# Output projection, router and scatter of a batch moved into the attention of the next two batches

## The chip, the cores and the metric

The kernel runs on one core of a Trainium2 chip. The metric is the time of one execution on the device, in microseconds (us). Engines: TensorE (PE; its weight loads are PEld), VectorE (DVE), ScalarE (ACT), GpSimd (POOL) and SyncE (SP), which here only issues transfers. Each engine runs its own instructions in order and waits on semaphores.

## The reference

The inputs are x (32 batches, 100 rows, 256 columns) and a context (32 batches, 1444 rows, 256 columns) with a mask. Everything is float32.

```python
# hs = layernorm(x); at = context
q, k, v = proj(hs, Wq, bq), proj(at, Wk, bk), proj(at, Wv, bv)      # 16 heads of 16
scores = clip(einsum('bhsd,bhtd->bhst', q, k) / 4, -50, 50)          # masked: -50
probs = softmax(scores); probs = probs / (probs.sum(-1) + 1e-8)
ctx = einsum('bhst,bhtd->bhsd', probs, v)
delta = clip(residual_scale, 0, 0.3) * (ctx @ Wo.T + bo)
x1 = x + tanh(g_xattn) * (layernorm(delta) * ln_gamma + ln_beta)
n = layernorm(x1)
logits = n @ router_w.T                                              # 8 experts
expert, weight = argmax(logits), softmax(top 2 of logits)[0]
out = x1 + tanh(g_ffn) * weight * (silu(n @ gate_w[expert]) * (n @ up_w[expert])) @ down_w[expert]   # hidden width 176
```

## The kernel before

**Head.** The 3200 rows of x lie in SBUF as 25 tiles of 128 rows (x_all). They are normalised, transposed and projected to queries, which stay in SBUF in transposed form (qc).

**Attention.** A batch has 4 chunks of 361 keys, a chunk has 3 units of 120 or 121 keys, so a batch has 12 units. For each unit TensorE forms the scores of all 16 heads (scores, L1153 to L1169), ScalarE takes the exponential with mask (expo, L988), VectorE clips it (clip, L682) and TensorE weighs the values (weigh_values, L1171 to L1190). The values have a 17th column of ones, so that sums of the exponentials come out beside the contexts. Keys and values of chunk g+1 are projected while chunk g is attended: keys behind the scores of a chunk's first unit (project_keys, two tiles), values behind those of the second (project_values, three tiles), and behind those of the third three units are weighed. Key and value projections use float32 split into a high and a low part: VectorE splits the incoming chunk (L662 and L667), and three matmuls stand for one. Key tiles and value tiles share two banks of PSUM, so that a projection waits until the previous tile has been taken out. ScalarE takes out keys (L976), VectorE values (value_tile, L675, one tile at a time). The contexts of half a batch gather in a bank of PSUM; ScalarE copies the first half over the batch's queries in qc (keep_ctx, L996), VectorE adds the second half (add_ctx, L689). POOL builds the masked queries of the next batch once the last scores of this one are done (build_q, L492). SP loads chunks, two ahead, and zeroes a part of the scratch rec_d in each batch (L431). Batches 1 to 30 run in a loop of the engines, the first and the last stand outside it.

**Output stage.** After all attention, 25 tiles of 128 rows pass through a pipeline of 11 steps (tile_steps, L354): ScalarE stages the contexts (L1020), TensorE transposes them (L1229), VectorE divides by the sums (L748 to L766), TensorE transposes (L1236), projects (L1246) and adds the bias by a matmul with the identity (L1247), ScalarE scales (L1030), VectorE takes moments (L773, L780), POOL the power -0.5 (roots, L537 and L540), VectorE forms the first residual (L784, L792) and its moments (L798, L805), again POOL the root, VectorE normalises (L810), TensorE transposes (L1253) and forms the logits (L1260). Beside it the expert weights are loaded in 16 pieces through a ring of four buffers (L443), copied to the high part by ScalarE (L1044), and their low part is formed by POOL (L546).

**Routing.** Then, for all rows at once, VectorE finds the first maximum, the second one and the weight, TensorE forms the rank of each row within its expert by matmuls with a triangle and with ones (L1276 to L1279), and POOL scatters the 25 tiles of rows of 260 columns (row, two columns of its normalisation, weight, token number) to the expert's region in rec_d (L561). VectorE makes a table of the tiles (L887 to L900); SP and PE read it into registers, 16 entries at a time (L450, L1322).

**Experts.** 32 tiles of 128 sorted rows are loaded (L456), normalised by ScalarE (L1062), pass gate, up and down projection with the weights of their expert, and are scattered to the output (L572).

## Time and profile before

| what | value |
|---|---|
| runs | 1517.83, 1520.41, 1521.73 us |
| median | 1520.41 us |
| the profiled execution: its own time | 1521.49 us |
| its span, first to last instruction | 1519.7 us |
| mean granted TensorE clock | 0.967 |
| busy in the span: PE, PEld | 1405.8, 1208.2 us (93%, 79%) |
| DVE, ACT, POOL | 878.7, 893.4, 202.7 us (58%, 59%, 13%) |

The busy time of PE comes from modelled ends of pipelined matmuls. The span of 1519.7 us is what rows and timelines count from; the 1.8 us around it belong to the execution's time and not to any row.

### The profile page before, as it was taken

The numbers are of one execution on the slowest core, as the hardware profiler recorded it, in microseconds if no ns is written. First come the engines' busy times: TensorE is split into PE (matmuls) and PEld (weight loads), VectorE is DVE, ScalarE is ACT, GpSimd is POOL, SyncE is SP. The second block draws the span as 40 slices with busy tenths as digits, with TensorE's granted clock in tenths as the row PEclk, the third lists the DMA queues.
The fourth block names the chain that finished last, engine by engine and source line by source line (L and its number), as shares of the span: only waits on it lengthen the run. The fifth ranks groups of instructions, "written<-read, shape, count | busy, mean of one in ns | idle before, by whom it ended". The sixth has DMA issues, their size and how long they took to land.

```text
span 1519.7 us, 57013 instructions
## 1 busy us (share of the span) xinstructions
PE 1405.8 (93%) x23414; PEld 1208.2 (79%) x23414; DVE 878.7 (58%) x1691; ACT 893.4 (59%) x941; POOL 202.7 (13%) x285
## 2 busy tenths in 40 slices
PE   4999999999999999999999999999999997882387
PEld 4888888888888888888888888888888886671387
DVE  7555555555555555555555555555555555994155
ACT  2566666666666666666666666666666665650254
POOL 3500000000000000000000000000000000555345
PEclk9999999999999999999999999999999998995599
DMA  4122222222222222222222222222222211101232
GB/s 153 55 66 65 63 63 63 63 63 63 63 63 63 63 63 63 63 63 63 63 63 63 63 63 63 63 63 63 63 63 63 63 30 40 53 26 46 81 96 66
DMA packets 62751, 97.05 MB, mean 64 GB/s; under 512 B 5830, under 2 KB 43185, under 8 KB 62706
## 3 DMA queue, kind: packets, MB, share of 16 engines
q1 hardware_dynamic: 58386, 89.05, 19.4%
q0 software_dynamic: 2736, 6.61, 1.2%
q10 hardware_dynamic: 1584, 0.80, 0.2%
q8 instruction: 27, 0.44, 0.1%
q14 instruction: 18, 0.15, 0.0%
HBM read 60.95 MB, written 36.41 MB: 64 GB/s over the span
## 4 chain that ended last, share of the span: by engine, by line
PE 87%; DVE 5%; issue 3%; POOL 2%; SPq 1%; DMA 1%; ACT 1%; DVEq 0%; POOLq 0%; ACTq 0%
PE ps L1095 44%; PE ps L1167 22%; PE ps L1186 18%; POOL rec_d L561 2%; DVE xn L810 1%; DMA mask_i<-mask_t 1%; PE ps L1290 1%; PE ps L1307 0%; DVE st_d L773 0%; ACT ex L988 0%; DVE hst_p L616 0%; SPq L419 0%; SPq L408 0%; DVE x_all L792 0%; SPq L450 0%
## 5 line engine op out<-in xcount | busy, mean ns | idle before, releaser
L988 ACT ACTIVATE ex<-ps,m_bias,m_scale 120x1600 f32<-120x1600 f32 (+1 forms) x384 | 648.2, 1688 | 446.0 <-PE ps L1167 446.0
L682 DVE TENSOR_SCALAR ex<-ex 120x1600 f32<-120x1600 f32 (+1 forms) x384 | 380.2, 990 | 348.5 <-ACT ex L988 348.5
L1167 PE MATMUL ps<-qbd,kt 32*121 32x200 f32 (+1 forms) x6144 | 365.9, 352 | 3.2 <-ACT ex L988 2.4
L1095 PE MATMUL ps<-wv_p,at_p 128*120 128x256 f32 (+1 forms) x2304 | 327.7, 291 | 0.0
L1095 PEld LDWEIGHTS ps<-wv_p,at_p 128*120 128x120 f32 (+1 forms) x2304 | 284.5, 182 | 47.2 <-ACT kt L976 31.2
L1167 PEld LDWEIGHTS ps<-qbd,kt 32*121 32x121 f32 (+1 forms) x6144 | 245.1, 177 | 74.0 <-ACT ex L988 47.0
L1186 PE MATMUL ps<-ex,v_sb 121*17 121x100 f32 (+1 forms) x12288 | 289.9, 250 | 2.1 <-DVE ex L682 2.0
L1095 PE MATMUL ps<-at_p,wk_p 128*128 128x362 f32 x1536 | 289.2, 337 | 0.0
L1186 PEld LDWEIGHTS ps<-ex,v_sb 121*17 121x17 f32 (+1 forms) x12288 | 259.2, 97 | 34.4 <-DVE ex L682 27.0
L1095 PEld LDWEIGHTS ps<-at_p,wk_p 128*128 128x128 f32 x1536 | 250.7, 189 | 31.5 <-issue 31.5
L675 DVE TENSOR_TENSOR v_sb<-ps,bv_sb 120x256 f32<-120x256 f32 (+1 forms) x384 | 162.0, 422 | 181.9 <-PE ps L1095 181.9
L492 POOL TENSOR_TENSOR qbd<-qc,head_mask 128x200 f32<-128x200 f32 x64 | 53.1, 849 | 1128.9 <-PE ps L1167 1128.9
L976 ACT ACTIVATE kt<-ps,bk_sb 128x362 f32<-128x362 f32 x256 | 129.1, 557 | 2.3 <-PE ps L1095 2.3
L667 DVE TENSOR_TENSOR at_p<-at_raw,at_p 128x722 fp32r<-128x722 f32 x128 | 116.0, 906 | 0.1
L662 DVE CAST at_p<-at_raw 128x722 fp32r<-128x722 f32 x128 | 69.0, 539 | 0.0
L1290 PE MATMUL ps<-ident,xsn 128*128 128x128 f32 x64 | 13.8, 302 | 49.9 <-ACT xsn L1062 45.3
L1290 PEld LDWEIGHTS ps<-ident,xsn 128*128 128x128 f32 x64 | 8.5, 153 | 50.6 <-ACT xsn L1062 45.7
L1062 ACT ACTIVATE xsn<-recs 128x256 f32<-128x256 f32 x32 | 19.3, 604 | 44.3 <-DMA recs<-rec_d 44.3
L905 DVE TENSOR_TENSOR xs_p<-ps,xs_p 128x256 fp32r<-128x256 f32 x32 | 13.6, 425 | 50.4 <-ACT xs_p L1069 47.3
L1095 PE MATMUL ps<-w_gu,xs_p 128*128 x192 | 42.5, 360 | 0.0
L572 POOL DMA_INDIRECT out<-y_out,dest x32 | 33.7, 1053 | 43.6 <-POOL dest L566 22.4
L1095 PE MATMUL ps<-hst_p,wq_p 128*128 128x320 f32 x120 | 23.2, 351 | 12.2 <-DVE hst_p L616 12.2
(153 smaller groups left out, 784.5 us busy)
## 6 DMA issues: line engine op xcount, KB each, us to landing
at_raw<-ctx_t SPq DMA_DIRECT2D x128, 361.0 KB, 3.0
rec_d<-zeros SPq DMA_DIRECT2D x31, 910.0 KB, 5.9
recs<-rec_d SPq DMA_DIRECT2D x32, 130.0 KB, 2.1
x_all<-x SPq DMA_DIRECT2D x5, 640.0 KB, 10.7
w_in<-w_ffn SPq DMA_DIRECT2D x8, 352.0 KB, 3.1
out<-y_out,dest POOLq DMA_INDIRECT x32, 2.5
rec_d<-x_all,slot_u POOLq DMA_INDIRECT x25, 2.5
w_in<-w_ffn SPq DMA_DIRECT2D x8, 48.0 KB, 1.9
```

The lines of the kernel that those rows point to most:

```text
L492: nc.gpsimd.tensor_tensor(qbd[:, m], q.unsqueeze(1).to_broadcast([P, HR, S]), head_mask[:], ALU.mult).then_inc(q_built, 1)
L572: nc.gpsimd.indirect_dma_start(out, bass.IndirectOffsetOnAxis(dest[:, j:j + 1], 0), y_out[:, j % NY], None, bounds_check=TOK - 1, oob_is_e ...
L662: dve.tensor_copy(at_p[:, s, 0, :, 0:CHUNK], at_raw[:, s]).then_inc(at_split, 1)
L667: dve.tensor_tensor(at_p[:, s, 1, :, 0:CHUNK], at_raw[:, s], at_p[:, s, 0, :, 0:CHUNK].bitcast(F32), ALU.subtract).then_inc(at_split, 1)
L675: dve.tensor_tensor(v_sb[0:n, c % NV, t, :, 0:HD], vps(t)[0:n].rearrange("p (h d) -> p h d", h=H), bv_sb[0:n].rearrange("p (h d) -> p h d" ...
L682: dve.tensor_scalar(e, e, EXP_LO, EXP_HI, ALU.max, ALU.min).then_inc(clipped, 1)
L976: ac.activation(kt[:, c % 2, m], kps(m), ACT.Identity, bias=bk_sb[:, m:m + 1]).then_inc(k_ready, 1)
L988: ac.activation(ex[0:n, u % NE], sps[0:n], ACT.Exp, bias=column(m_bias, n, t, g), scale=column(m_scale, n, t, g)).then_inc(exped, 1)
L1095: last = pe.matmul(dst, lhs(a, k), rhs(b, k), start=q == 0, stop=q == len(todo) - 1)
L1167: last = pe.matmul(sps[0:n, i, m * HR * S:(m + 1) * HR * S], kt[rows, c % 2, m, o:o + n], qbd[rows, m].rearrange("p h s -> p (h s)"), star ...
L1186: last = pe.matmul(ctx_ps(half)[32 * j:32 * j + VW, s * S:(s + 1) * S], v_sb[0:n, c % NV, t, h, :], ex[0:n, u % NE, i, col:col + S], start ...
L1290: last = pe.transpose(xst_ps(j % 2)[:, kc * P:(kc + 1) * P], xsn[:, j % 2, kc * P:(kc + 1) * P], ident[:])
```

## The change

Each batch gets its output projection, residual, router, ranks and scatter while the two next batches are attended. While batch b is attended, the one before it (p = b-1) goes as far as its projected delta, and the one before that (q = b-2) from the residual to the scatter. In detail:

- Contexts go to a buffer of their own (cb), not over the queries. VectorE transposes them in blocks of 32 x 32, divides by the sums, and transposes back in blocks; with the rows of Wo loaded in the matching order, that is the layout that the projection wants. TensorE's transposes L1229 and L1236 and the bias matmul L1247 go; VectorE adds the bias as it takes out the delta.
- The residual scale is folded into gamma and into the variance. The batch's rows of x are loaded again by SP (x_in), and beta is added to them by POOL.
- Choice, second best, weight and slot are found for one batch of 100 rows; a running count (earlier) takes the place of the count over all tiles. The scatter writes 100 rows, 32 times. A region of rec_d is 32 tiles in place of 26.
- The first two value tiles of a chunk lie in one bank and are taken out by one instruction; the units have 120, 120 and 121 keys. The small results of the side work lie in the free half of the other bank; TensorE waits for the last value tile before the second key tile, and for both key tiles before the third value tile.
- The expert weights are loaded right behind the queries' projection, into the place of the low part, and POOL alone splits them: eight pieces ahead of the masked queries of batch 1, eight behind.
- After the last batch, the same steps run once for the last batch and for the one before it, woven together; the table follows.

The diff, cut to its core:

```diff
+            def batch_loads(b):                        # SP
+                zero_rows(b)
                 for c in range(CPB):
                     sp.wait_ge(at_split, b * 2 * CPB + 2 * (c - 1))
                     load_chunk(b, c)
+                    if c == 1 and not (isinstance(b, int) and b < 3):
+                        load_rows(b - 2)
...
+            route_constants()                          # POOL
+            clear_weights()
+            pool.wait_ge(route_consts, 14)
+            split_weights(range(0, SPLITS // 2))
+            pool.wait_ge(scored, UPB)
+            build_q(1)
+            pool.wait_ge(gates_applied, 3)
+            add_beta(0)
+            add_beta(B - 1)
+            split_weights(range(SPLITS // 2, SPLITS))
+            with pool.Fori(2, B) as b:
                 pool.wait_ge(scored, b * UPB)
                 build_q(b)
+                follow(b - 2)        # root_of_delta, root_of_x1, keep_token, scatter
+                add_beta(b - 1)
...
+            def split_weights(some):
+                pool.wait_ge(w_loaded, 16 * NWLOAD)
+                for k in some:
+                    hi, lo = piece(k)
+                    nc.gpsimd.tensor_copy(hi, lo.bitcast(F32)).then_inc(w_hi, 1)
+                    pool.wait_ge(w_hi, k + 1)
+                    nc.gpsimd.tensor_tensor(lo, lo.bitcast(F32), hi.bitcast(F32), ALU.subtract).then_inc(w_lo, 1)
...
+            def value_pair(g, c):                      # VectorE
+                dve.wait_ge(v_projected, g * NKT + 2)
...
+                dve.tensor_tensor(v_sb[0:n, c % NV, 0:2, :, 0:HD],
+                                  ps[0:n, 0, 0:2 * D].rearrange("p (t h d) -> p t h d", t=2, h=H),
...
+            def turn_ctx(p):
+                dve.wait_ge(ctx_saved, p + 1)
+                dve.transpose(ct[:].rearrange("p g n -> p (g n)"), cb[:].rearrange("p g n -> p (g n)")
+                              ).then_inc(ctx_turned, 1)
...
                     if v == 0 and after_next:
                         split_hi(g + 2, c)
                     if v == 2 and after_next:
                         split_lo(g + 2, c)
+                    if q is not None:
+                        if u == 0:
+                            centre_delta(q)
+                            first_residual(q)
+                        if u == 1:
+                            moments_of_x1(q)
+                        if u == 2:
+                            keep_affine(q)
+                        if u == 7:
+                            dve.wait_ge(k_ready, (g + 1) * KC + KC)
+                            keep_logits(q, small)
+                            choose_expert(q)
+                        if u == 8:
+                            second_best(q)
+                        if u == 9:
+                            weigh(q)
+                        if u == 10:
+                            if more:
+                                dve.wait_ge(k_ready, (g + 1) * KC + KC)
+                            find_slots(q, small)
+                    if p is not None:
+                        if u == 3:
+                            add_ctx(p)
+                        if u == 4:
+                            turn_ctx(p)
+                        if u == 5:
+                            denominators(p)
+                        if u == 6:
+                            scale_ctx(p)
+                            turn_back(p)
+                    if v == 1 and more:
+                        value_pair(g + 1, c + 1)
+                    if u == UPB - 1 and p is not None:
+                        moments_of_delta(p)
                     clip(b * UPB + u, u)
                     if v == 1 and more:
+                        value_last(g + 1, c + 1)
+                    if u == UPB - 2 and p is not None:
+                        keep_delta(p)
...
+                    if q is not None:                  # ScalarE, behind the exponential of unit u
+                        if u == 2:
+                            norm_x1(q)
+                        if u == 5:
+                            ac.wait_ge(v_ready, (g + 2) * NKT)
+                            keep_xn(q, ps[:, 1, SIDE:SIDE + KC * S])
+                        if u == 8:
+                            exp_gap(q)
...
                     scores(b, u, g)                    # TensorE
+                    if v == 0:
+                        if more:
+                            project_keys(g + 1, c + 1, 0)
+                        if not (isinstance(b, int) and b == 0 and u == 0):
+                            pe.wait_ge(v_ready, (g + 1) * NKT)
+                        if u == 0 and p is not None and q is not None:
+                            pe.wait_ge(delta_ready, q + 1)
+                        if u == 6 and q is not None:
+                            logits(q, small)
+                        if u == 9 and q is not None:
+                            rank(q, small)
+                        if more:
+                            project_keys(g + 1, c + 1, 1)
+                    if v == 1:
+                        if more:
+                            project_values(g + 1, c + 1, 0)
+                            project_values(g + 1, c + 1, 1)
+                            pe.wait_ge(k_ready, (g + 1) * KC + KC)
+                        if u == 4 and q is not None:
+                            transpose_xn(q, ps[:, 1, SIDE:SIDE + KC * S])
+                        if u == 7 and q is not None:
+                            pe.wait_ge(logits_kept, q + 1)
+                        if u == 10 and q is not None:
+                            pe.wait_ge(rank_read, q + 1)
+                        if u == 10 and p is not None:
+                            project_ctx(p, ps[0:S, 1, SIDE:SIDE + D])
+                        if more:
+                            project_values(g + 1, c + 1, 2)
```

The new small functions, in words: keep_logits copies 8 columns; choose_expert is six linked operations on 8 columns (add to the running count, maximum, compare, first index, minimum, equal), second_best three, weigh three, find_slots four; keep_affine writes two columns of the row's record; denominators are three operations on 16 columns a row, scale_ctx two on half the contexts each. logits and rank are two matmuls with 8 columns each, transpose_xn two transposes of 100 x 128, project_ctx two matmuls of 256 columns.

## Rows read from the trace of the kernel before

**Rows 1.** The page, the chain that ended last: share of the span by engine.

```profile
PE 87%; DVE 5%; issue 3%; POOL 2%; SPq 1%; DMA 1%; ACT 1%; DVEq 0%; POOLq 0%; ACTq 0%
```

**Rows 2.** Busy time by stage: stretch, length, each engine (instructions), clock, DMA share, GB/s.

```profile
600.80:639.00 38.20, 38.19 (x705) 32.50 (x701) 21.80 (x33) 24.24 (x22) 1.67 (x2) 1.00 0.20 63
1281.10:1378.20 97.10, 76.11 (x450) 64.84 (x450) 87.74 (x353) 52.20 (x116) 50.89 (x70) 0.90 0.16 46
```

**Rows 3.** Timeline around the end of attention and routing: start, duration, engine, operation.

```profile
1280.54 0.57 DVE L689 TENSOR_TENSOR qc<-ps,qc 128x400 f32<-128x400 f32 x1 [1.12 <-PE ps L1186]
...
1282.03 3.47 DVE L828 MEMSET w_db<- 128x4096 f32 x1 [0.92 <-DVE qc L689]
...
1386.54 0.35 DVE L887 TENSOR_TENSOR full_at<-ps,full_at 1x200 f32<-1x200 f32 x1
...
1389.84 0.25 DVE L900 CAST tab<-tab_f 1x64 int32<-1x64 f32 x1
...
1428.84 0.60 ACT L1062 ACTIVATE xsn<-recs 128x256 f32<-128x256 f32 x1 [44.32 <-DMA recs<-rec_d]
```

**Rows 4.** Timeline of one chunk in attention, TensorE and VectorE.

```profile
605.00 0.95 PE L1167 MATMUL ps<-qbd,kt 32*120 32x200 f32 x16
...
608.01 0.98 DVE L682 TENSOR_SCALAR ex<-ex 120x1600 f32<-120x1600 f32 x1
...
608.37 0.95 PE L1167 MATMUL ps<-qbd,kt 32*120 32x200 f32 x16
...
609.25 2.26 PE L1186 MATMUL ps<-ex,v_sb 120*17 120x100 f32 x96
...
611.44 0.95 PE L1167 MATMUL ps<-qbd,kt 32*121 32x200 f32 x16
```

**Rows 5.** Groups of instructions, output stage to first expert row: count, busy us, mean ns.

```profile
L540 POOL TENSOR_TENSOR mv<-var_eps,minus_half 128x2 f32<-128x2 f32 x23 | 16.1, 701 | 1.8
...
L773 DVE BATCH_NORM_STATS2 st_d<-dlt 128x6 f32<-128x256 f32 x25 | 10.3, 412 | 2.9 <-ACT dlt L1030 2.9
...
L818 DVE COPY lg<-ps 128x8 f32<-128x8 f32 x25 | 3.6, 145 | 4.2 <-PE ps L1260 4.2
```

**Rows 6.** Line 561, the scatters: duration ns min/median/max, first and last start.

```profile
L561 POOL DMA_INDIRECT rec_d<-x_all,slot_u x25: 956/960/1225, 1387.6 to 1418.2; - x25
...
DMA to landing us min/median/max: 2.4/2.5/2.8
```

**Rows 7.** Timeline of TensorE in the output stage.

```profile
1309.90 0.44 PE L1253 MATMUL ps<-ident,xn 128*128 128x128 f32 x2 [0.91 <-DVE xn L810]
1310.17 0.60 PE L1229 MATMUL ps<-ident,stg 128*128 128x128 f32 x4
1310.61 1.03 PE L1246 MATMUL ps<-wo_sb,ctxt 128*128 128x256 f32 x4
1311.47 0.59 PE L1247 MATMUL ps<-bo_sb,ident 128*128 128x256 f32 x2
1311.91 0.51 PE L1260 MATMUL ps<-rw_sb,xts 128*128 128x8 f32 x4
```

**Rows 8.** Timeline of a batch border: POOL's queries, TensorE's next scores.

```profile
628.62 1.67 POOL L492 TENSOR_TENSOR qbd<-qc,head_mask 128x200 f32<-128x200 f32 x2 [36.55 <-PE ps L1167]
...
630.61 0.64 PEld L1167 LDWEIGHTS ps<-qbd,kt 32*121 32x121 f32 x16 [0.24 <-issue]
```

**Rows 9.** Lines 443 and 546, loads and splits of the expert weights: duration ns.

```profile
L443 SPq DMA_DIRECT2D w_in<-w_ffn x33: 310/422/597, 1281.1 to 1360.7; - x33
...
L546 POOL TENSOR_TENSOR w_gu<-w_in,w_gu x8: 1668/1908/1923, 1289.9 to 1333.6; 128x704 fp32r<-128x704 f32 x8
```

**Rows 10.** Timeline of the output stage: a POOL subtraction and VectorE's residual beside it.

```profile
1294.76 1.67 POOL L546 TENSOR_TENSOR w_gu<-w_in,w_gu 128x704 fp32r<-128x704 f32 x1 [1.19 <-ACT w_gu L1044]
1294.79 1.92 DVE L792 SCALAR_TENSOR_TENSOR x_all<-zed,mv,x_all 128x256 f32<-128x256 f32 x1
```

**Rows 11.** Line 792, the residual: duration ns min/median/max.

```profile
L792 DVE SCALAR_TENSOR_TENSOR x_all<-zed,mv,x_all x25: 439/443/1933, 1294.8 to 1369.8; 128x256 f32<-128x256 f32 x25
```

More of the change, by code:

```diff
@@ L396, in sources, with last_one, rows_of, x_of @@
             return found
-        def landed(k):
-            return 16 * sum(len(sources(q)) for q in range(k % WRING, k + 1, WRING))
-        def piece_of_step(t, slot):
-            if slot != FIRST_PIECE % 2:
-                return None
-            return (t - FIRST_PIECE) // 2
+        NWLOAD = sum(len(sources(k)) for k in range(SPLITS))
+        def last_one(p):
+            return 1 if isinstance(p, int) and p == B - 1 else 0
+        def rows_of(p):
+            return rec[0:S, last_one(p)]
+        def x_of(p):
+            return x_in[0:S, last_one(p)]
         @block.sync
@@ L935, in _ @@
         def _(ac):
[L937 removed]
+            for dst, src in ((bq_twin, bq), (bk_sb, bk), (rw_sb, router)):
                 ac.dma_start(dst[:], src).then_inc(params_loaded, 16)
@@ L1039, in split_high @@
-            def split_high(k):
-                ac.wait_ge(w_loaded[k % WRING], landed(k))
-                if k == NGU:
-                    ac.wait_ge(pad_set, 1)
-                src, (hi, _) = ring(k)
-                ac.copy(hi, src).then_inc(w_hi, 1)
-            def step(t, slot):
-                for behind, work in ((0, stage), (4, scaled_delta), (2, transposed_ctx), (8, transposed_xn)):
-                    if exists(t - behind):
-                        work(t - behind, (slot - behind) % 2)
-                k = piece_of_step(t, slot)
-                if k is not None and 0 <= k < SPLITS:
-                    split_high(k)
@@ L1277, in _ @@
-            pe.matmul(rank, ones[:], before[:, 1].rearrange("p n e -> p (n e)"), start=False, stop=True
-                      ).then_inc(ranked, 1)
-            pe.matmul(ps[:, 1, 0:E], ones[:], upto[:, NBLK], start=True, stop=True).then_inc(ranked, 1)
+            pe.wait_ge(wo_loaded, 16 * G * HR)
+            attend(0, None, None, False)
+            attend(1, 0, None, False)
+            pe.wait_ge(side_set, 3)
+            pe.wait_ge(route_consts, 14)
+            with pe.Fori(2, B - 1) as b:
+                attend(b, b - 1, b - 2, False)
@@ L1281, in _ @@
+            pe.wait_ge(rank_read, q + 1)
+            rank(p, ps[0:S, 6, 0:E])
+            pe.wait_ge(counted, 1)
+            pe.matmul(ps[0:S, 7, 0:E], ones[0:S, 0:S], r_a[0:S], start=True, stop=True).then_inc(totals_done, 1)
             pe.wait_ge(w_lo, SPLITS)
-            pe.wait_ge(pad_set, 2)
+            pe.wait_ge(pad_set, 1)
             pe.wait_ge(tab_ready, 1)
```

797 lines of the change are left out of this document (411 added, 386 removed).

## The prediction

> **What bounds the kernel now.** I read the chain of waits first: it runs through TensorE for 87% of the span [rows 1]. The busy times by stage split the rest [rows 2]. In a batch of attention (38.2 us) TensorE is busy 38.19 us, VectorE 21.80, ScalarE 24.24. The output stage that follows is 97.1 us in which VectorE has 87.74 us of work. The experts are the last 90.9 us, from 1428.84. Between the two lie routing, 25 scatters and the load of the table: from the last addition of contexts, at 1280.54, to the first row normalised for an expert, at 1428.84, pass 148.3 us [rows 3]. That stretch is what the change can remove; attention is what it can lengthen.
>
> The timeline of one chunk shows how attention is held [rows 4]. Scores start at 605.00, 608.37 and 611.44: slots of 3.37 and 3.07 us, and one more of 3.1 with the key matmuls, filled with score, value and weighing matmuls back to back. Four chunks of three slots are the 38.2 us. Nothing on TensorE is free here, so each matmul that is added costs its own time. VectorE is free for 16.4 us in a batch, and late work on it is forgiven: the second clip of the chunk starts at 608.01 and ends at 609.0, and what needs it is the third of three weighings that start at 609.25 and take 2.19 us, so it is due at 609.25 + 2/3 x 2.19 = 610.7. That is 1.7 us of slack.
>
> **The change, part by part, against the profiled execution (1521.5 us, its span 1519.7; the median of the runs is 1520.4, so 1.1 is taken off at the end).**
>
> *The end.* The stage for 25 tiles goes; 30 of 32 batches are already scattered when attention ends. What remains is one chain for the last batch with the one before woven in. From the last addition of contexts I count, with 0.15 us for an operation of some columns and 0.41 for one of 256, 0.70 for a power on POOL [rows 5] and 0.05 for a handoff: block transpose, three denominators, two scalings, transpose back 2.6; projection on TensorE 1.4; delta, its moments, the root and the residual 3.2, plus 1.7 for the same of the batch before on the in-order VectorE; moments and root of the new row 1.8; affine columns, ScalarE's normalisation, two transposes, copy and router 3.2; choice 1.4, second best 0.6, ranks and slots 2, weight 0.6. That is 18.5. The table is the same eleven operations as before, 1386.54 to 1390.09, 3.6 us. After it the order of before stands: the last scatter started at 1418.2 and had landed 2.5 us later [rows 6], SP then read the table and loaded the first rows, and ScalarE started at 1428.84: 8.1 us from landing. The last scatter now lands before the table is done, so it hides. Sum 18.5 + 3.6 + 8.1 = 30.2, say 31. **Gain 148.3 - 31 = 117 us**, between 103 (each handoff three times as long, TensorE at half its clock) and 122. The experts run as before; their clock starts low in both, since TensorE idles ahead of them in both.
>
> *TensorE in each batch.* Added are two projection matmuls, two transposes, two router matmuls and two rank matmuls. From start to start in the output stage: projection 1310.61 to 1311.47, 0.86; transposes 1309.90 to 1310.17, 0.27; router at most its busy 0.51, taken as 0.4; ranks have the router's shape, 0.4 [rows 7]. Sum 1.93. The bias matmul of before (L1247) goes to VectorE. Each of the four groups also brings a boundary at which the weight load may stand for 0.24 us, as the second row of [rows 8] shows in brackets; part is in the pitches above already, so the bounds are 1.93 and 2.9, and I take 2.3. **Cost 31 x 0.86 + 30 x 1.07 + 30 x 0.4 = 71 us**, 57 to 92. Below 57 too, if giving the first two value tiles one wait less gains 0.1 us a chunk, 12 in all.
>
> *VectorE in each batch.* About 33 operations come in: 12 wide ones near 0.41 [rows 5], the block transpose of 512 columns, and some 20 small ones of 0.15 to 0.2. With handoffs this is about 9.5 us; pairing the value tiles returns about 0.15 a chunk. VectorE goes from 21.8 to about 31 in 40.5. The trace shows no block transpose: from below 0.41 (half its columns), from above 2 us (four times that for twice the columns and a slower operation); I take 0.7. It stands in the fifth unit ahead of the paired eviction, where 2 us would put the clip 1.3 late, still inside the 1.7 of slack. The choice (eight linked operations, 1.6 us) starts when the second key tile is out and ends as the second value tile is projected. The residual in the batch's first unit waits for a root that POOL forms only behind the masked queries, near 1.9 us into the unit at the earliest; behind it on VectorE stands that unit's clip, due some 7 us in. Nothing is paid; if the slack goes, what is late next is the eviction of the last value tile, for which TensorE now waits before the second key tile.
>
> *ScalarE* gets a normalisation (0.6), a copy (0.4) and one small exponent, each behind the third exponential of a chunk, where TensorE weighs and ScalarE stands idle over 1 us. Nothing is paid. *SP* gets one 100 KB load a batch behind the second chunk, and zeroing for a few more rows; DMA is at 0.20 in a batch [rows 2]. Nothing. The seven further small loads on ScalarE's queue at the start are issued ahead of its first copy, which waits for TensorE anyway; 0 to 1 us.
>
> *POOL at the batch border.* POOL now does, in this order, roots and token column, scatter, beta, and only then the masked queries of the next batch. At the border of before it built them in 1.67 us from 628.62, and TensorE began the next scores at 630.61 [rows 8]. The scatter waits for the slots of the eleventh unit. With T the start of that unit's scores, slots are out near T + 1.8, the scatter (25 started within 30.6 us, so 1.3 each [rows 6]) ends at 3.1, beta at 4.6, the scores of the last unit are done at 5.3, queries at 7.0, and TensorE asks for them at 7.45. Covered by 0.4 us only.
>
> *The expert weights.* They are loaded and split during the first two batches, 16 pieces. Attention begins near 1280.5 - 32 x 38.2 = 58, batch 1 near 96, and the queries that POOL's clearing waits for are stored some 5 us before attention. VectorE's clearing of the same tile took 3.47 us [rows 3]; with 4 for POOL's, SP starts at 57. It issues 33 loads at 0.42 us [rows 9]; with gaps and landing the weights are in at about 76. POOL then needs for the first eight pieces a copy (not in the trace: from above a subtraction's time, from below half of it) and a subtraction of 1.67 to 1.92 [rows 9] each: 20 to 31 us, to 96 to 107, before it builds the queries of batch 1, due at 96. TensorE stands once for 2 to 20 us; I take 8. While POOL subtracts, a VectorE operation can stand still: beside POOL's piece at 1294.76 the residual took 1.92 us [rows 10], where its median is 0.44 [rows 11]. That is in the 20.
>
> The same pair of rows weighs on every batch: POOL's operations and VectorE's exclude each other for whole operations, and the scatter now runs beside the clips of 0.98 us [rows 4]. All 25 scatters of before ran while VectorE had almost nothing to do, so no row tests it; taking none of it for the sum, I carry it as rival (c). By the Trainium skill, page "SBUF — State Buffer", section "SBUF: two separate sides", a transfer issued from POOL has its descriptors written through the port pair that such a VectorE operation holds; the section after it gives 620 ns alone and about 3100 beside a copy. That would be, as an estimate from the page, up to 2.5 us a batch, and a sum higher by up to 75.
>
> **Sum.** 1521.5 - 117 + 71 + 8 - 1.1 = **1482 us**.
>
> **The rivals.**
> (a) *Cheap groups*, chance 0.20: the boundaries vanish in the pipeline and the paired tiles give back some: 1520.4 - 119 + 57 + 2 = 1460. For it, starts in the output stage follow each other closely; against it, every wait in attention shows its 0.24.
> (b) *VectorE late*, 0.14: linked operations inside the loop cost more than 0.05 a handoff and push the value evictions past TensorE's new wait. At 1 us a batch: 1482 + 30 = 1512. The 16.4 free microseconds speak against it.
> (c) *POOL late, the slower end*, 0.10: scatter, beta and queries do not fit ahead of the border. If the slots come 0.6 us later, and beta and queries each wait for one VectorE operation of 0.4 to 1 us, queries are ready at T + 9.1 in place of 7.45: 1.65 x 30 = 50, so 1532. For it: [rows 10]; against it: the residual's median of 0.44, so a hit is the exception. The skill's page named above would put its delay in the same place. It decides above about 1.3 us a batch, where the 39 us of gain are used up.
> (d) *A long first stand*, 0.06: the splits take 20 us more than TensorE can wait out, 1494.
> That it does something else than it says has no chance that I can see: the code replaces every step of the stage.
>
> **How the numbers follow.** The forecast has 0.50. A measurement of this kernel tells about 0.3%, 4.5 us, from no change. Cases (a), (d) and the forecast lie on the faster side; (b) nearly all; (c) on the slower: 0.86 faster, 0.04 same, 0.10 slower. The range reaches from below (a), 1450 with the 12 us of the paired tiles in full, through the upper bounds of forecast and (b), to 1518, and leaves out (c).
>
> **What would show it.** The stretch from the last addition of contexts to the first normalised row near 31 us. A batch of attention near 40.5 us, with TensorE at 1.00 of its time and no releaser on VectorE or POOL. POOL's masked queries ending before the next scores. The first scores of batch 1 some 8 us late, once. A batch over 41.5 us, with idle time ahead of L1167 of a new batch put down to POOL, would be (c); idle time ahead of the key matmuls put down to the value eviction would be (b).

## The result, and the profile after

The changed kernel takes 1445.45 us (median, 1444.57 to 1445.49), the one before beside it 1520.88 (1517.83 to 1521.73): a ratio of 0.9506, 95% interval 0.949 to 0.9523. The forecast was 1482 with a range from 1450: the direction was right, the size was 36.5 us too careful. The profiled span went from 1519.7 to 1442.8 us, 76.9 less, at a mean granted clock of 0.978.

The page, engines' busy time and the chain that ended last (for [rows 1]):

```profile
PE 1368.4 (95%) x23408; PEld 1189.5 (82%) x23408; DVE 998.1 (69%) x2236; ACT 874.6 (61%) x920; POOL 323.4 (22%) x424
...
PE 90%; POOL 2%; SPq 2%; DVE 2%; issue 1%; DMA 1%; ACT 1%; POOLq 0%; DVEq 0%; ACTq 0%
```

**The end.** The timeline from the last addition of contexts to the first row normalised for an expert (for [rows 3]):

```profile
1323.67 0.57 DVE L750 TENSOR_TENSOR cb<-ps,cb 128x400 f32<-128x400 f32 x1 [1.00 <-PE ps L1289]
...
1326.85 2.00 PE L1315 MATMUL ps<-wo_sb,nt 128*100 128x256 f32 x4 [3.25 <-DVE nt L783]
...
1342.04 0.99 POOL L579 DMA_INDIRECT rec_d<-rec,slot_u  x1 [3.25 <-DVE rec L865]
...
1344.32 0.18 DVE L1011 CAST tab<-tab_f 1x64 int32<-1x64 f32 x1
...
1352.46 0.60 ACT L1167 ACTIVATE xsn<-recs 128x256 f32<-128x256 f32 x1 [12.71 <-DMA recs<-rec_d]
```

These 148.3 us are now 1352.46 - 1323.67 = 28.8: 119.5 less. The experts after them take 90.3 in place of 90.9. The last operation of the table ends 20.8 us after the start of the last addition, where the forecast's two terms gave 22.1.

**A batch.** Busy time by stage, one batch of attention and then the end, in columns of stretch, length, each engine, clock, DMA share and GB/s (for [rows 2]):

```profile
617.00:656.17 39.17, 39.16 (x710) 33.81 (x711) 28.02 (x63) 25.30 (x24) 6.80 (x10) 1.00 0.23 69
1323.67:1352.46 28.79, 6.78 (x26) 4.87 (x26) 15.70 (x70) 2.19 (x6) 5.00 (x10) 0.53 0.06 16
```

From first scores to first scores (616.87 to 656.17 below) a batch lasts 39.3 us, not the 40.5 foretold, and TensorE still fills all of it. VectorE has 28.0 us of work in it. At the end TensorE runs at a granted clock of 0.53 on the mean, near its 1.2 GHz level, so that the projection, 1.03 us in attention, takes 2.00.

The timeline of TensorE through that batch shows what fills it. The first rows are a chunk without new work and its value slot; the others are the four new groups and the first scores of each chunk (for [rows 4, 7]):

```profile
616.87 0.95 PE L1270 MATMUL ps<-qbd,kt 32*120 32x200 f32 x16
...
620.86 2.40 PE L1200 MATMUL ps<-wv_p,at_p 128*120 128x256 f32 x18
623.18 0.95 PE L1270 MATMUL ps<-qbd,kt 32*121 32x200 f32 x16
...
626.25 0.95 PE L1270 MATMUL ps<-qbd,kt 32*120 32x200 f32 x16
...
631.71 0.34 PE L1298 MATMUL ps<-ident,xn 100*128 100x100 f32 x2
...
635.77 0.95 PE L1270 MATMUL ps<-qbd,kt 32*120 32x200 f32 x16
...
637.76 0.44 PE L1304 MATMUL ps<-rw_sb,xts 128*100 128x8 f32 x4
...
645.52 0.95 PE L1270 MATMUL ps<-qbd,kt 32*120 32x200 f32 x16
...
647.50 0.26 PE L1309 MATMUL ps<-choice,tri 100*100 100x8 f32 x2
...
648.96 0.95 PE L1270 MATMUL ps<-qbd,kt 32*120 32x200 f32 x16
...
651.35 1.03 PE L1315 MATMUL ps<-wo_sb,nt 128*100 128x256 f32 x4
```

Three things are read from such starts. A value slot goes from 620.86 to 623.18: 2.32 us; before, it was 605.88 to 608.37, 2.49 (the row of its start stands with the first experiment). A chunk without new work takes 9.4 us (616.87 to 626.25). The chunk with the router takes 645.52 - 635.77 = 9.75, the one with ranks and projection 10.65. By comparing slot with slot, the groups come to 0.17 (transposes), 0.39 (router), 0.37 (ranks) and 0.86 (projection): 1.79 us a batch. Against them stand four value slots 0.17 shorter, 0.7 together.

**The first stand.** POOL splits the first weights, and TensorE waits for the queries of batch 1; timelines of POOL and TensorE, then busy time by stage just behind the stand (for [rows 9, 10]):

```profile
76.64 1.61 POOL L544 CAST w_gu<-w_gu 128x704 fp32r<-128x704 f32 x1 [19.57 <-DMA w_db<-w_ffn]
...
101.65 1.83 POOL L546 TENSOR_TENSOR w_gu<-w_gu 128x704 fp32r<-128x704 f32 x1
103.44 1.16 POOL L508 TENSOR_TENSOR qbd<-qc,head_mask 128x200 f32<-128x200 f32 x2
```

```profile
86.11 0.88 PE L1289 MATMUL ps<-ex,v_sb 120*17 120x100 f32 x32 [1.16 <-DVE ex L744]
87.61 0.88 PE L1289 MATMUL ps<-ex,v_sb 120*17 120x100 f32 x32 [0.62 <-DVE ex L744]
...
104.75 1.70 PE L1270 MATMUL ps<-qbd,kt 32*120 32x200 f32 x16 [6.32 <-POOL qbd L508]
```

```profile
106.00:109.00 3.00, 3.00 (x17) 2.62 (x10) 0.69 (x1) 2.09 (x2) 2.84 (x4) 0.50 0.00 0
109.00:112.00 3.00, 3.00 (x28) 2.44 (x27) 0.30 (x1) 1.41 (x3) 2.92 (x3) 0.82 0.00 0
```

Eight pieces, each a copy and a subtraction, last from 76.6 to 103.5, and the scores of batch 1 start at 104.75, 8.6 us later than in the trace of before (96.12). The stand on POOL's queries is 6.3 of them. The other 2.3 were lost in batch 0, where VectorE was late beside the pieces: 1.16 and 0.62 on two clips, and 0.55 on the split of a chunk. TensorE has idled, and its granted clock is at 0.50, the 1.2 GHz level, until about 109: the first scores and keys (104.75 to 110.21) take 2.4 us more than in other batches.

**The border.** Timeline of the last slot before the next batch (for [rows 8]), then line 579, the scatters (for [rows 6]):

```profile
651.41 1.10 POOL L579 DMA_INDIRECT rec_d<-rec,slot_u  x1 [28.91 <-DVE slot_u L875]
...
652.33 1.02 DVE L744 TENSOR_SCALAR ex<-ex 120x1600 f32<-120x1600 f32 x1
652.55 1.39 POOL L551 TENSOR_TENSOR x_in<-x_in,bet 100x256 f32<-100x256 f32 x1
...
654.20 1.69 POOL L508 TENSOR_TENSOR qbd<-qc,head_mask 128x200 f32<-128x200 f32 x2 [0.26 <-PE ps L1270]
...
656.16 0.64 PEld L1270 LDWEIGHTS ps<-qbd,kt 32*120 32x120 f32 x16 [0.24 <-POOL qbd L508]
```

```profile
L579 POOL DMA_INDIRECT rec_d<-rec,slot_u x32: 988/1098/1308, 180.1 to 1342.0; - x32
...
DMA to landing us min/median/max: 2.7/2.8/3.0
```

The queries are ready at 655.9 and TensorE takes them at 656.16, with the 0.24 that a wait shows at every such place: POOL is just in time. With T = 648.96, the start of the eleventh unit's scores, the scatter starts at T + 2.45, where the forecast had the slots out at 1.8. It ends at 3.55 (forecast 3.1) and the bias column at 4.98 (4.6). The queries then wait for the scores of the last unit in any case, and are ready at 6.93 (7.0).

### The profile page after: what moved, and what is told of

It is laid out like the page before. It is cut to its first block, busy times and chain, and to the rows that moved or that the text cites. A ratio compares the mean times of both kernels' runs of the same rounds, so it can differ in the third digit from the quotient of the medians.

```text
span 1442.8 us, 58400 instructions
## 1 busy us (share of the span) xinstructions
PE 1368.4 (95%) x23408; PEld 1189.5 (82%) x23408; DVE 998.1 (69%) x2236; ACT 874.6 (61%) x920; POOL 323.4 (22%) x424
## 4 chain that ended last, share of the span: by engine, by line
PE 90%; POOL 2%; SPq 2%; DVE 2%; issue 1%; DMA 1%; ACT 1%; POOLq 0%; DVEq 0%; ACTq 0%
PE ps L1200 44%; PE ps L1270 23%; PE ps L1289 19%; PE ps L1315 2%; POOL w_gu L546 1%; SPq L445 1%; POOL w_gu L544 1%; PE ps L1304 1%; PE ps L1399 1%; DMA mask_i<-mask_t 1%; PE ps L1416 1%; DVE hst_p L663 0%; SPq L410 0%; PE ps L1298 0%; SPq L399 0%
## 5 line engine op out<-in xcount | busy, mean ns | idle before, releaser
L1270 PE MATMUL ps<-qbd,kt 32*120 32x200 f32 (+1 forms) x6144 | 366.6, 353 | 7.8 <-POOL qbd L508 6.3
L1270 PEld LDWEIGHTS ps<-qbd,kt 32*120 32x120 f32 (+1 forms) x6144 | 245.6, 178 | 78.9 <-ACT ex L1104 30.9
L1289 PE MATMUL ps<-ex,v_sb 120*17 120x100 f32 x12288 | 289.9, 250 | 3.8 <-DVE ex L744 3.8
L1289 PEld LDWEIGHTS ps<-ex,v_sb 120*17 120x17 f32 x12288 | 258.8, 98 | 36.2 <-issue 30.9
L579 POOL DMA_INDIRECT rec_d<-rec,slot_u x32 | 35.2, 1099 | 873.7 <-DVE slot_u L875 808.7
L725 DVE TENSOR_TENSOR v_sb<-ps,bv_sb 120x512 f32<-120x512 f32 x128 | 88.6, 692 | 156.2 <-PE ps L1200 152.8
L737 DVE TENSOR_TENSOR v_sb<-ps,bv_sb 121x256 f32<-121x256 f32 x128 | 53.1, 415 | 0.0
L551 POOL TENSOR_TENSOR x_in<-x_in,bet 100x256 f32<-100x256 f32 x32 | 42.5, 1328 | 1.1
L1315 PE MATMUL ps<-wo_sb,nt 128*100 128x256 f32 x128 | 33.9, 389 | 3.4 <-DVE nt L783 3.3
L556 POOL TENSOR_SCALAR wide_d<-mv_d,rsc,eps_ln 100x1 f32<-100x1 f32 x32 | 36.0, 1124 | 1.4 <-DVE mv_d L795 1.4
```

What stands on the lines that cost most here:

```text
L725: dve.tensor_tensor(v_sb[0:n, c % NV, 0:2, :, 0:HD], ps[0:n, 0, 0:2 * D].rearrange("p (t h d) -> p t h d", t=2, h=H), bv_sb[0:n].rearrange ...
L737: dve.tensor_tensor(v_sb[0:n, c % NV, t, :, 0:HD], vps(t)[0:n].rearrange("p (h d) -> p h d", h=H), bv_sb[0:n].rearrange("p (h d) -> p h d" ...
L1270: last = pe.matmul(sps[0:n, i, m * HR * S:(m + 1) * HR * S], kt[rows, c % 2, m, o:o + n], qbd[rows, m].rearrange("p h s -> p (h s)"), star ...
L1289: last = pe.matmul(ctx_ps(half)[32 * j:32 * j + VW, s * S:(s + 1) * S], v_sb[0:n, c % NV, t, h, :], ex[0:n, u % NE, i, col:col + S], start ...
L1315: last = pe.matmul(dst, nt[:, m, 0:S], wo_sb[:, m], start=m == 0, stop=m == KC - 1)
```

## The experiments

Every kernel is compared with the kernel before. Where the edit is made in the changed kernel, its 1445.5 us are what to compare with.

**Pairing alone** (in the kernel before: the order of key lengths, one bank and one instruction for two value tiles, one wait of TensorE less; the waits of the key tiles follow the new banks). The core of the edit:

```diff
-KEYS = [121, 120, 120]
+KEYS = [120, 120, 121]
...
-            return ps[:, t % KC, 0:D]
+            return ps[:, t // 2, t % 2 * D:(t % 2 + 1) * D]
...
-                if t < KC:
-                    pe.wait_ge(k_ready, g * KC + t + 1)
-                else:
-                    pe.wait_ge(v_ready, g * NKT + 1)
+                if t != 1:
+                    pe.wait_ge(k_ready, g * KC + 1 + t // 2)
```

> The kernel before with the change of the value tiles alone: the first two in one bank, taken out by one instruction, the third in the other bank. Theory W (a tile's eviction was waited for): the value projections of a chunk fall from 2.49 us to 2.33, as in the changed kernel; 0.16 x 4 in each batch, 20 us over 32 batches, so 1500 us. Rival G (the boundaries of the added groups are cheap and the pairing gives nothing): 1520 us and 2.49.

Measured: 1497.85 us, ratio 0.9853 (0.9836 to 0.9869), 22.8 us less than the kernel before beside it (1520.6). The key slots stay within 0.03 us of what they were. The value slot is 605.39 to 607.72, 2.33 us, as in the changed kernel:

```profile
605.39 2.40 PE L1106 MATMUL ps<-wv_p,at_p 128*120 128x256 f32 x18
607.72 0.95 PE L1176 MATMUL ps<-qbd,kt 32*121 32x200 f32 x16
```

**One wait more, already met** (pairing alone, and a wait between the first two value tiles).

```diff
-                if t != 1:
-                    pe.wait_ge(k_ready, g * KC + 1 + t // 2)
+                pe.wait_ge(k_ready, g * KC + 1 + t // 2)
```

> The kernel of pair_alone with one more wait on TensorE between the first and the second value tile, on a count that has been reached before the first tile starts. Theory W, by which only a late wait costs: as pair_alone, within 2 us. Rival N, by which each wait in the loop costs 0.1 to 0.16 us whether it is met or not: 12 to 20 us more than pair_alone, 1512 to 1520.

Measured: 1497.89 us, ratio 0.985 (0.9828 to 0.9872). A wait that is met costs TensorE nothing that can be measured here.

**Two instructions in place of one** (the changed kernel, VectorE taking the paired tiles out one by one; TensorE's waits unchanged).

```diff
-                n = KEYS[0]
-                dve.tensor_tensor(v_sb[0:n, c % NV, 0:2, :, 0:HD],
...
-                                  ALU.add).then_inc(v_ready, 2)
+                for t in range(2):
+                    n = KEYS[t]
+                    dve.tensor_tensor(v_sb[0:n, c % NV, t, :, 0:HD], vps(t)[0:n].rearrange("p (h d) -> p h d", h=H),
+                                      bv_sb[0:n].rearrange("p (h d) -> p h d", h=H), ALU.add).then_inc(v_ready, 1)
```

> The changed kernel with the pair taken out by two instructions of 256 columns once both tiles are projected; layout and the waits of TensorE stay. Theory W, by which TensorE's waits made the gain: within 1 us of the changed kernel, 1445. If it is the single instruction that matters (VectorE has 0.15 us less a chunk), 0.15 x 4 x 31 = up to 19 us more, 1464.

Measured: 1446.36 us, 0.9512 (0.9496 to 0.9528), the same as the changed kernel. So the gain is not in VectorE's instruction, and by the run before it is not in the number of TensorE's waits. What is left is a wait that was late, or the new place of the tiles in the banks. The traces decide it. In the kernel before, the third value tile goes to the bank of the first one and waits until VectorE has taken that one out. Timeline of the slot, then of the weight loads from 607.34 on, which are the third tile's:

```profile
605.88 2.56 PE L1095 MATMUL ps<-wv_p,at_p 128*121 128x256 f32 x18
606.98 0.42 DVE L675 TENSOR_TENSOR v_sb<-ps,bv_sb 121x256 f32<-121x256 f32 x1 [1.14 <-PE ps L1095]
```

```profile
607.46 0.76 PEld L1095 LDWEIGHTS ps<-wv_p,at_p 128*120 128x120 f32 x6
```

The same six loads in pairing alone (timeline from 606.86 on):

```profile
606.79 0.78 PEld L1106 LDWEIGHTS ps<-wv_p,at_p 128*121 128x121 f32 x6
```

The loads of a slot follow each other every 0.12 us. The third tile's first one comes 1.40 us into the slot with pairing (606.79 - 605.39), and 1.58 before (607.46 - 605.88): 0.18 late. It starts 0.05 behind the end of VectorE's instruction (606.98 + 0.42 = 607.40), and the trace of before has this 0.05 in 127 of its 128 value slots. The late wait is what TensorE paid.

**The scatter twice** (in the changed kernel, the second one into a tensor of its own; the waits count both, not shown).

```diff
-                nc.gpsimd.indirect_dma_start(rec_d, bass.IndirectOffsetOnAxis(slot_u[0:S, at:at + 1], 0), rows_of(p),
-                                             None).then_inc(scattered, 16)
+                for to in (rec_d, rec_copy):
+                    nc.gpsimd.indirect_dma_start(to, bass.IndirectOffsetOnAxis(slot_u[0:S, at:at + 1], 0), rows_of(p),
+                                                 None).then_inc(scattered, 16)
```

> The changed kernel with each scatter done twice, the second time into a buffer that nothing reads. In the changed kernel the masked queries end some 0.25 us before TensorE takes the next scores. If POOL is that near to the border, a further 1.1 to 1.4 us of it is late by 0.9 to 1.1 us at 29 borders: 26 to 33 us more, 1471 to 1478, with POOL named as releaser of line 1270. If POOL has room that the rows don't show: under 5 us more.

Measured: 1491.74 us, 0.9811 (0.9795 to 0.9828): 46 us more than the changed kernel, above what was expected. Timeline of POOL at a border, with TensorE's wait:

```profile
669.49 1.10 POOL L581 DMA_INDIRECT rec_d<-rec,slot_u  x1 [28.89 <-DVE slot_u L877]
670.89 1.36 POOL L581 DMA_INDIRECT rec_copy<-rec,slot_u  x1 [0.30 <-issue]
672.28 1.41 POOL L552 TENSOR_TENSOR x_in<-x_in,bet 100x256 f32<-100x256 f32 x1
673.66 1.95 POOL L509 TENSOR_TENSOR qbd<-qc,head_mask 128x200 f32<-128x200 f32 x2
...
675.66 0.95 PE L1272 MATMUL ps<-qbd,kt 32*120 32x200 f32 x16 [1.43 <-POOL qbd L509]
```

The waits of this trace put 49.6 us in 30 places on POOL's queries; 7.8 of them are the stand of batch 1, which was 6.3. The added work is 1.36 + 0.3 us, and TensorE stands for 1.43 of it at such a border: there was hardly any slack to take it.

**The scatter twice, the bias column first** (in the kernel of the last experiment).

```diff
                 keep_token(q)
+                if q is not None:
+                    add_beta(q + 1)
                 scatter(q)
...
                 build_q(b)
                 follow(b - 2)
-                add_beta(b - 1)
```

> The second scatter of each row (which cost 46 us alone), with the bias column added ahead of the first one. Theory Q (POOL's queue ahead of the border holds TensorE, so what counts is what stands between the slots and the masked queries): 1.4 us less of it at each of 31 borders, of the 46 us nearly all comes back, 1445 to 1452. Rival R (the second scatter costs through its writes or the handshake with VectorE, not through the place in POOL's queue): 1485 to 1492, as before.

Measured: 1450.67 us, 0.9531 (0.9516 to 0.9546). Of the 46 us, 41 come back, with the second scatter's writes still there. What counts is what stands in POOL's queue between the slots and the queries.

**The bias column first, alone** (the same edit in the changed kernel).

> POOL adds the bias column for the next batch's row ahead of the scatter, not behind it. Theory P1 (POOL's order at the border holds TensorE): the trace of the changed kernel shows TensorE idle on the masked queries 6.9 us in its weight loads and 6.3 us once (batch 1), so nearly all but the stand of batch 1 is small: a gain of 0 to 4 us, 1442 to 1446. Theory P2 (the border is free and nothing is left to win there): 1446, unchanged. Rival P3: the addition now stands beside a VectorE operation that it delays, and the scatter, which is last of the tail too, ends later: 1446 to 1450.

Measured: 1444.01 us, 0.949 (0.9474 to 0.9506), not told apart from the changed kernel. The bias column now takes 0.74 us where it took a median of 1.39 beside a clip, the queries are ready at 655.1, and TensorE's wait there still shows 0.24:

```profile
653.47 1.64 POOL L508 TENSOR_TENSOR qbd<-qc,head_mask 128x200 f32<-128x200 f32 x2 [1.70 <-PE ps L1271]
...
655.42 0.64 PEld L1271 LDWEIGHTS ps<-qbd,kt 32*120 32x120 f32 x16 [0.24 <-issue]
```

So the border costs nothing in the changed kernel, though the scatter done twice shows that it begins to cost just above what stands there.

**Block transposes twice** (each first into a tile that nothing reads).

```diff
+                for n in range(1):
+                    dve.transpose(more_ct[:, n], cb[:].rearrange("p g n -> p (g n)"))
                 dve.transpose(ct[:].rearrange("p g n -> p (g n)"), cb[:].rearrange("p g n -> p (g n)")
...
+                for n in range(1):
+                    dve.transpose(more_nt[:, n], cn[:].rearrange("p m n -> p (m n)"))
```

> Each of the two block transposes of VectorE is done twice, the first time into a tile of its own that nothing reads: 1.15 us more of VectorE in each batch, 0.70 of it in one piece ahead of the eviction of the paired value tiles. Theory V0 (VectorE's work in attention is covered by slack, as the forecast took it): unchanged but for 1 us in the tail, 1446 to 1448. Rival V1 (VectorE already decides at a few places, so that what is added is paid): up to 1.15 x 31 = 36, so 1460 to 1482.

Measured: 1445.35 us, 0.9498 (0.9482 to 0.9514): nothing. VectorE's work in the loop of attention is covered, and 1.15 us more of it would be.

**Router matmuls twice.**

```diff
-                pe.wait_ge(xts_ready, p + 1)
-                for kc in range(KC):
-                    last = pe.matmul(dst, xts[:, kc], rw_sb[:, kc], start=kc == 0, stop=kc == KC - 1)
+                for _ in range(2):
+                    pe.wait_ge(xts_ready, p + 1)
+                    for kc in range(KC):
+                        last = pe.matmul(dst, xts[:, kc], rw_sb[:, kc], start=kc == 0, stop=kc == KC - 1)
```

> TensorE does the two router matmuls of each row twice, with a wait between that is already met. Theory G (a group of two such matmuls costs what the slot showed, 0.39 us, boundary with it): 32 x 0.39 = 12.5, so 1458 to 1460. Rival H (it costs its pitch of 0.4 and a boundary of 0.4 as the forecast took it): 26, so 1472. Rival L (only its columns count, 0.2): 1452.

Measured: 1455.74 us, 0.9568 (0.9552 to 0.9584), 10.3 more. By the traces, the last addition of contexts moves from 1323.67 to 1334.36, 10.7 us for the 30 routers inside attention: 0.36 each. That is nearest to theory G. The added pair stands beside its like, so it says nothing of the border to other matmuls; the group's slot of 0.39, with both borders in it, does. No charge stands on top of the pitch of 0.4.

**Five pieces ahead of batch 1, eleven behind.**

```diff
-            split_weights(range(0, SPLITS // 2))
+            split_weights(range(0, 5))
...
-            split_weights(range(SPLITS // 2, SPLITS))
+            split_weights(range(5, SPLITS))
```

> Of the sixteen weight pieces, POOL splits five (not eight) before it builds the masked queries of batch 1, and eleven behind them. Theory W1 (TensorE stands at the border of batch 1 because POOL still splits): the scores of batch 1 start 8.6 us earlier, near 96 us, and the 2.4 us go too that the clock after that stand costs; the eleven others cost nothing, since POOL has over 30 us free in a batch. 1446 - 9 = 1437, from 1435 to 1440. Rival: the splits that move behind the border delay the queries of batch 2 or VectorE's clips of batch 1 by as much, and the time stays at 1444 to 1447.

Measured: 1438.68 us, 0.9455 (0.9439 to 0.9471), 6.8 less than the changed kernel, short of 9. The stand is gone and the slow clock with it (1.00 in batch 1). But in batch 0 TensorE waits 3.1 us for two clips, where VectorE's lateness had cost 2.3, and the eleven pieces stand beside the clips of batch 1, where it waits 1.9 more. By these, 6.3 + 2.4 - 0.8 - 1.9 = 6.0; the spans differ by 5.9. The stretch of batch 1, then two of its waits:

```profile
96.50:143.00 46.50, 44.54 (x839) 37.82 (x839) 40.87 (x47) 27.50 (x23) 38.52 (x30) 1.00 0.26 77
```

```profile
127.73 0.88 PE L1289 MATMUL ps<-ex,v_sb 120*17 120x100 f32 x32 [1.10 <-DVE ex L744]
129.22 0.88 PE L1289 MATMUL ps<-ex,v_sb 120*17 120x100 f32 x32 [0.62 <-DVE ex L744]
```

**Both edits** (five pieces, and the bias column first).

> Both edits together: POOL splits five pieces before the masked queries of batch 1 and eleven behind them, and adds the bias column ahead of the scatter. Theory S (the two act at different places and add up, 6.8 us of the first and 1.4 of the second beside the changed kernel's 1445.5): 1437, from 1436 to 1438.5. Rival: the eleven splits and the earlier bias column meet on POOL in batch 1 and cost what the second wins: 1439.

Measured: 1439.08 us, 0.946 (0.9443 to 0.9477), not told apart from 1438.68. The earlier bias column adds nothing that can be measured, as it did alone; whether its 1.4 us were ever there is open.

**Pieces spread over three batches** (against the kernel with both edits).

```diff
-            split_weights(range(5, SPLITS))
-            with pool.Fori(2, B) as b:
+            split_weights(range(5, 8))
+            for b in (2, 3):
+                pool.wait_ge(scored, b * UPB)
+                build_q(b)
+                follow(b - 2)
+                split_weights(range(4 * b, 4 * b + 4))
+            with pool.Fori(4, B) as b:
```

> As the kernel before this one, but the eleven pieces are spread: three behind the masked queries of batch 1, four behind the work for the first row in batch 2, four in batch 3. Theory C (clips of 2.4 us beside back-to-back subtractions made TensorE wait 1.7 us in batch 1, and a shorter run of pieces in each batch leaves VectorE time to catch up): 1 to 2 us less, 1435 to 1436. Rival D (each piece delays whatever clip stands beside it, and the slack is used up wherever four stand together): the same 1437, or more, since batches 2 and 3 also have the rows' operations on VectorE.

Measured: 1455.42 us, 0.9561 (0.9548 to 0.9575), 16 more than both edits: neither theory. The edit put the pieces in the wrong place. They follow the scatter, which waits for slots until just ahead of the border, so four pieces stand between it and the queries. Timeline of POOL:

```profile
173.33 1.26 POOL L579 DMA_INDIRECT rec_d<-rec,slot_u  x1 [11.23 <-issue]
174.61 1.23 POOL L544 CAST w_da<-w_da 128x512 fp32r<-128x512 f32 x1
...
184.77 1.17 POOL L508 TENSOR_TENSOR qbd<-qc,head_mask 128x200 f32<-128x200 f32 x2
```

TensorE stood twice at these borders, 15.6 us together, and its mean clock from 185 to 230 us was 0.95. What either theory said of clips stays untested by this run.

**Pieces where POOL is idle** (against the changed kernel: three a batch, behind the token column, in batches 2 to 7; the loop starts at 8).

```diff
                 keep_token(q)
+                if isinstance(q, int):
+                    split_weights(range(3 * q, min(3 * q + 3, SPLITS)))
+                if q is not None:
+                    add_beta(q + 1)
                 scatter(q)
...
-            split_weights(range(0, SPLITS // 2))
...
-            split_weights(range(SPLITS // 2, SPLITS))
-            with pool.Fori(2, B) as b:
+            for b in range(2, 8):
```

> No piece of the weights is split before batch 2; in each of batches 2 to 7 three pieces are (one in the last), behind the token column of the row and ahead of the bias column and the scatter, where POOL stood idle for 16 us. Bias column ahead of the scatter as before. Theory C (what the pieces cost is only where they stand: ahead of the border, or back to back beside clips): the waits on clips of batches 0 and 1 go too (2.1 and 1.7 us beside five-and-eleven, which has 1439), so 1434 to 1436. Rival D (three pieces in a row delay a clip by up to 2 us in each of six batches, with the row's operations on VectorE besides): 1438 to 1446. Rival E (the pieces end behind the slots and push the scatter to the border): above 1446.

Measured: 1440.98 us, 0.9477 (0.9464 to 0.9489). Rival D: 2.3 us above the five and eleven pieces. Timelines of POOL, VectorE and TensorE around the first three pieces:

```profile
140.37 1.69 POOL L546 TENSOR_TENSOR w_gu<-w_gu 128x704 fp32r<-128x704 f32 x1
...
143.62 2.23 POOL L546 TENSOR_TENSOR w_gu<-w_gu 128x704 fp32r<-128x704 f32 x1
```

```profile
140.42 2.49 DVE L749 TENSOR_SCALAR ex<-ex 120x1600 f32<-120x1600 f32 x1
...
144.22 1.63 DVE L827 SCALAR_TENSOR_TENSOR rec<-mv_x,root_x 100x1 f32<-100x1 f32 x1
```

```profile
148.28 0.95 PE L1275 MATMUL ps<-qbd,kt 32*120 32x200 f32 x16 [1.36 <-ACT ex L1109]
```

A clip of 0.98 us takes 2.49 and an operation on one column, 0.16 elsewhere, takes 1.63. ScalarE's normalisation waits for that column, the exponential queued behind it is late, and TensorE waits 1.36 us. TensorE's waits on that exponential come to 6.4 us in 7 places, where the changed kernel has 1.0 in 2. VectorE is late here, as in rival (b) of the forecast, but through POOL's pieces and not through linked operations.

## Why the prediction was wrong in size

In spans, the last addition of contexts moved by 1323.67 - 1280.54 = 43.1 us; the forecast had 71 + 8 = 79. That difference of 36 is the error of 36.5: 22.8 for the paired tiles and 16 for the groups, less the 3 by which the first stand and its clock were dearer.

- **The sum left the paired value tiles out.** They stood as "0.1 us a chunk, 12 in all" beside the sum, as something that could lower the bound. Alone they are worth 22.8 us, 0.16 to 0.18 in each chunk. The step that failed: the value slot's 2.49 us was taken as filled back to back ("nothing on TensorE is free here") and fixed. It held a wait of TensorE: the third tile's loads came 0.18 us late, behind the eviction of the first tile. The trace of before had what was needed.
- **TensorE's groups were sized too high.** The 0.86 of the projection held. The transposes measured 0.17, not 0.27; router and ranks 0.39 and 0.37 for 0.4 each; the 30 x 0.4 for boundaries measured nothing. The 0.24 that a weight load shows in brackets at a border is no charge on top of the pitch: at 656.17 the scores start as the weighing matmuls before them end (656.16). The bounds were slips besides: by its own rates the forecast's 57 is 58.8, and its 92 about 88. In place of 71 it was 31 x 0.86 + 30 x 0.93 = 54.6, so 16 too many. This is rival (a), *Cheap groups*, with both its causes. Its 57 for the groups is near the 54.6, but it had the pairing neither in its price nor, in the low end of the range, at more than 12.
- **The end** was right: 117 foretold, 119.5 measured, with 20.8 for the 22.1 up to the table and 8.0 for the 8.1 behind it. One thing was not as told. The last scatter starts at 1342.04 and lands 2.74 us later, at 1344.78; the table is done at 1344.50. So the scatter is 0.3 us behind it and does not hide.
- **The expert weights** came out near by some luck: batch 1 starts 8.6 us late for 8, but the stand is 6.3 and VectorE's lateness in batch 0 the rest, which the forecast had only inside its 20. The clock behind the stand, 2.4 us, was in no term.
- **VectorE, "nothing is paid"**: right in the loop, where 1.15 us more of it a batch changes nothing; beside POOL's pieces in batch 0 it cost 2.3. Its busy time of 28.0 is below the 31 foretold. The block transpose took 0.70 us, the value chosen between 0.41 and 2 without a row for it:

```profile
L756 DVE STREAM_TRANSPOSE ct<-cb x32: 697/705/711, 121.1 to 1324.3; 128x512 f32<-128x512 f32 x32
```

- **POOL's border**: 0.4 us of cover was forecast, and the border is that near: 1.66 us of POOL's work added there cost 46 us, close to the 50 us that rival (c) gave for a lateness of 1.65 a batch (the lateness measured is 1.43). Part of the rival did come about: the slots were 0.65 us late, and the bias column took 1.39 in place of 0.74. It cost nothing, because the scatter took 1.10 in place of the 1.3 taken, and because the queries wait for the last unit's scores in any case. The Trainium skill, page "SBUF — State Buffer", section "A bandwidth-pool intuition that's wrong (but worth ruling out)", gives about 3100 ns for a transfer issued from POOL beside a copy on VectorE. Here the scatter's instruction took a median of 1098 ns in attention and 960 before [rows 6], and the scatter landed after 2.8 us and 2.5, so the delay of up to 2.5 us a batch did not appear.

The terms as measured give the shift back: 54.6 - 22.8 + 8.6 + 2.4 = 42.8, against 43.1. With 119.5 and 0.5 at the end that makes 1519.7 + 42.8 - 120.0 = 1442.5 for a span of 1442.8. (The 22.8 counts batch 0 too, whose 0.7 is already in the 8.6, so the match is good to about 1 us.)

What is not settled: no run moved the first tile's eviction alone, with banks and waits as they were. That the wait for it cost the 0.17 is read from the start of the loads in 127 of 128 slots, and from their not being late in pairing alone. VectorE's new work came to 6.2 us a batch (28.0 beside 21.8), not 9.5; why was not followed up.

## What to carry to other kernels

Before a bottleneck engine's time is called filled, compare each of its slots with the pitch of the same matmuls elsewhere, and look at when each of its waits is released: here a buffer freed 0.14 us after its use was due (607.40, for a load due near 607.27) cost 0.17 us in every chunk, and no row of the profile named idle time for it. When work is moved onto an in-order queue, look for the last instruction ahead of it that waits long: what is put behind that one stands at the border, and what is put ahead of it may be free (41 of 46 us came back by one exchange). Work on POOL was not free where POOL stood idle, if VectorE beside it had less slack than a whole POOL instruction; the splits of the weights cost some microseconds of TensorE's waits in each of the four places tried, least with five pieces ahead of the first border.

## What the runs showed of the hardware

- A small group of matmuls between others cost about its pitch, 0.36 us for two of 8 columns in fp32, and a wait that is already met costs nothing that can be measured (one more in each of 128 chunks: 1497.89 us beside 1497.85).
- POOL and VectorE held each other up for about a whole instruction, small ones too: a VectorE operation on one column took 1.63 us in place of 0.16, a clip 2.49 in place of 0.98, POOL's bias column 1.39 in place of 0.74. A scatter issued by POOL took 1.10 in place of 0.96, and landed 2.8 us later in place of 2.5. The Trainium skill, page "SBUF — State Buffer", section "SBUF: two separate sides", calls the port pair that the two share an exclusive lock, held for the whole instruction; for POOL's and VectorE's own operations these traces agree (the one-column operation ends at 145.85, as POOL's subtraction of 143.62 does).
- TensorE's granted clock was at 0.50, the 1.2 GHz level, from 104.75 to about 109 us, behind a stand of 6.3 us, and at 1.00 (2.4 GHz) from 112 on. Behind a stand of 1.43 us in the kernel with two scatters (675.66) the scores took their usual 0.95.
